# First pair of graphs projected in fp32 from the landed buffers; the second pair's projections moved into slot 0; another order of transfers

**Profile.** One profiled execution on the slowest core, in us unless ns is written; L12 is line 12 of the kernel. 1 busy time (PEld: TensorE's weight loads), 2 busy tenths in 40 slices (PEclk: granted clock), 3 DMA queues, 4 the chain that ended last, 5 costly groups with the idle time before them and its releaser, 6 DMA issues.

```text
span 288.5 us, 6305 instructions; the slowest of 8 cores (284.3 to 288.5 us)
## 1 busy us (share of the span) xinstructions
PE 264.8 (92%) x1924; PEld 194.0 (67%) x1924; DVE 231.5 (80%) x705; ACT 214.1 (74%) x623; POOL 141.7 (49%) x281
## 2 busy tenths in 40 slices
PE   7897999999999999999999999998999999767860
PEld 6684777778777787777777665554666677545640
DVE  2858679788697898978877659885898999989873
ACT  2377787778767688688788746789778886787864
POOL 1141061360732836327058586438366657276875
PEclk9999899999999999999999999999999999999997
DMA  6899666000000000000031333063231131412313
GB/s 174 197 268 280 227 202 280 0 3 1 2 1 2 0 2 1 3 0 2 0 76 36 57 57 73 0 75 76 40 70 36 37 39 37 78 36 56 126 67 117
DMA packets 31170, 20.47 MB, mean 71 GB/s; under 512 B 26144, under 2 KB 27296, under 8 KB 30752
## 3 DMA queue, kind: packets, MB, share of 16 engines
q1 hardware_dynamic: 31136, 20.06, 28.2%
HBM read 11.67 MB, written 2.10 MB: 48 GB/s over the span
## 4 chain that ended last, share of the span: by engine, by line
issue 26%; PE 25%; POOLq 18%; POOL 13%; DVE 7%; DMA 6%; SPq 2%; ACT 2%; ACTq 0%; DVEq 0%
PE bank L88 13%; DMA a_xt<-in_xt 6%; POOLq L882 4%; POOLq L363 3%; POOLq L361 3%; POOL s_x L366 3%; POOL n_shift L884 2%; PE bank L1359 2%; PE bank L1369 2%; POOL n_y L1489 2%; POOL a_w_raw L1457 2%; POOLq L877 2%; PE bank L774 2%; POOLq L345 2%; POOLq L365 2%
## 5 line engine op out<-in xcount | busy, mean ns | idle before, releaser
L434 ACT ACTIVATE bank<-bank,a_negmax 128x128 f32<-128x128 f32 x128 | 44.3, 354 | 12.5 <-DVE a_negmax L562 12.4
L344 POOL TENSOR_TENSOR a_gate<-a_exp_adj,s_adj 128x256 f32<-128x256 f32 x8 | 6.6, 821 | 73.6 <-ACT a_exp_adj L427 73.6
L574 DVE SCALAR_TENSOR_TENSOR a_prob<-bank,a_weight,a_gate 128x128 f32<-128x128 f32 x128 | 36.0, 344 | 1.1
L88 PE MATMUL bank<-a_xt_hi,a_w_hi 128*128 128x256 f16 x128 | 35.8, 279 | 0.0
L88 PE MATMUL bank<-a_xt_lo,a_w_hi 128*128 128x256 f16 x128 | 35.6, 278 | 0.0
L88 PE MATMUL bank<-a_xt_hi,a_w_lo 128*128 128x256 f16 x128 | 35.4, 276 | 0.0
L774 PE MATMUL bank<-a_w_out,a_ctx_t 128*128 128x256 f32 x128 | 30.9, 384 | 0.0
L434 ACT ACTIVATION_READ_ACCUMULATOR bank<-bank,a_negmax 128x1 f32 x128 | 28.2, 220 | 0.0
L562 DVE TENSOR_REDUCE a_negmax<-bank 128x4 f32<-128x512 f32 x32 | 20.6, 684 | 7.9 <-PE bank L736 7.6
L774 PEld LDWEIGHTS bank<-a_w_out,a_ctx_t 128*128 128x128 f32 x128 | 23.5, 193 | 3.4 <-issue 0.3
L890 ACT ACTIVATE s_x<-n_y,n_shift,n_rstd 128x256 f32<-128x256 f32 x41 | 24.1, 594 | 1.1 <-POOL n_shift L884 1.1
(11 more groups left out here) (202 smaller groups left out, 784.4 us busy)
## 6 DMA issues: line engine op xcount, KB each, us to landing
a_xt<-in_xt SPq DMA_DIRECT2D x8, 256.0 KB, 15.1
s_x<-in_x SPq DMA_DIRECT2D x2, 1024.0 KB, 15.2
result<-s_x SPq DMA_DIRECT2D x7, 256.0 KB, 2.4
a_w_raw<-in_w_qkv SPq DMA_DIRECT2D x3, 512.0 KB, 7.2
s_adj_t<-in_adj_t SPq DMA_DIRECT2D x1, 1024.0 KB, 14.5
s_adj<-in_adj SPq DMA_DIRECT2D x1, 896.0 KB, 14.1
a_w_out<-in_w_out SPq DMA_DIRECT2D x1, 512.0 KB, 16.8
b_w_in<-in_w SPq DMA_DIRECT2D x1, 512.0 KB, 12.0
```

The costliest lines, as they stand in the source:

```text
L88: last = nc.tensor.matmul(dst, left[a][kt], right[b][kt], start=i == 0, stop=i == len(passes) - 1)
L434: last = nc.scalar.activation(block, block, ACT.Exp, bias=self.negmax[s][:, c:c + 1], accum_out=self.rowsum[s][:, c:c + 1])
L574: last = nc.vector.scalar_tensor_tensor(out=self.prob[s][:, c, :], in0=self.ps_score[s][:, c * N:(c + 1) * N], scalar=self.weight[s][:, c: ...
```

**Timings so far.**

- time before, median of 3 runs: 290.03 us (289.61 to 290.21)
- the profiled execution: 290.8 us; span 288.5 us (core 7, the slowest)
- spans of the cores: 284.8, 285.0, 284.5, 287.6, 285.1, 284.3, 284.9, 288.5 us
- busy, core 7: PE 264.8 us (92%), DVE 231.5 (80%), ACT 214.1 (74%), POOL 141.7 (49%)

**Computes.**

```python
qkv = (x @ W_qkv).reshape(B, N, HEADS, 3, DIM_HEAD)
q, k, v = (jnp.transpose(qkv[..., i, :], (0, 2, 1, 3)) for i in range(3))
dots = jnp.einsum('bhid,bhjd->bhij', q, k) * scale
attn = jax.nn.softmax(dots, axis=-1) * LA
attn = attn + LG * adj + LD * jnp.exp(-dist)      # dist is adj too
out = jnp.einsum('bhij,bhjd->bhid', attn, v)
return out @ W_out + b_out
...
x = _layernorm(x + _L0_gnn_ref(x, nodemask, adj, adj, L0_gnn_W_qkv, L0_gnn_W_out, L0_gnn_b_out), axis=-1)
x = _layernorm(x + _L1_gnn_ref(x, adj, L1_gnn_W), axis=-1)
x = _layernorm(x + _L2_gnn_ref(x, adj, ...), axis=-1)
x = _layernorm(x + _L3_gnn_ref(x, adj, L3_gnn_W, L3_gnn_a), axis=-1)
```

**Modification.** Pair 0 is projected by fp32 products straight from the landed `xt` and `w_raw`, without scales and halves; Q and K are loaded in halves, one for each piece. Seven identity products stand ahead of it (before: 17 at four places, and two more ahead of the first scores). The magnitudes, scales and halves of Q, K and pair 1 are made beside the projections and scores of pair 0; those of V come after the first context and its halves in slot 1. Pair 1's four Q and K pieces are all projected in slot 0; before, two of them were made ahead of it. The transfers are issued in another order: the first two graphs' mask rows and `adj` ahead of V, `adj` in three parts, `xt[2]` and `xt[3]` ahead of `b_out`, `w_out` and `x`. Steps that prepare the weights of later layers are moved by a slot or so, with some norm roots of layer 1 at its end. Left out of the diff below are semaphore counts that follow from these, and the moves of the later layers but for the first.

```diff
--- before.py
+++ after.py
...
@@ -190,26 +190,31 @@
 
     m, r = divmod(g, 2)
     last = PAIRS_OF_GRAPHS - 1
+    if g == 0:
+        return None, (1, QA), (1, KA), (1, QB), (1, KB)
...
 A_COLUMNS, B_COLUMNS, ALL_COLUMNS = slice(0, INNER // 2), slice(INNER // 2, INNER), slice(0, INNER)
-WEIGHT_ORDER = [(Q, A_COLUMNS), (Q, B_COLUMNS), (K, A_COLUMNS), (K, B_COLUMNS), (V, ALL_COLUMNS)]
-
-PIECES_AT_START = [(0, QA), (0, QB), (0, KA), (0, KB), (1, QA), (1, KA), (0, V0)]
+WEIGHT_ORDER = [(Q, A_COLUMNS), (K, A_COLUMNS), (Q, B_COLUMNS), (K, B_COLUMNS), (V, ALL_COLUMNS)]
+
+LOADED_PARTS = [(Q, A_COLUMNS), (Q, B_COLUMNS), (K, A_COLUMNS), (K, B_COLUMNS), (V, ALL_COLUMNS)]
+
+WHOLE = 1
+PIECES_AT_START = [(0, QA), (0, QB), (0, KA), (0, KB), (0, V0)]
 PIECE_ORDER = PIECES_AT_START + [piece for g in range(G) for piece in pieces_beside(g) if piece]
 
 
 X, W, W1, W2A, W2B, W3 = range(6)
-RUN_ORDER = [(X, 0), (W, Q), (W, K), (X, 1), (W, V), (X, 2)]
+RUN_ORDER = [(W, Q), (W, K), (X, 1), (W, V), (X, 2)]
 RUNS_AT_START = len(RUN_ORDER)
...
@@ -285,20 +291,23 @@
     def sync(self, sp):
         sh, d = self.sh, self.sh.dram
         sp.dma_start(self.xt[:, 0], d["xt"][0]).then_inc(self.xt_loaded[0], 16)
-        for i in range(3):
-            sp.dma_start(self.w_raw[:, i], d["w_qkv"][:, i]).then_inc(self.w_loaded[i], 16)
-            if i == 0:
-
+        for i in range(4):
+            part, columns = LOADED_PARTS[i]
+            sp.dma_start(self.w_raw[:, part, :, columns], d["w_qkv"][:, part, :, columns]).then_inc(self.w_loaded[i], 16)
+            if i == 1:
                 for s in range(2):
                     sp.dma_start(self.mask_u8[64 * s:64 * s + G, :], d["nodemask"]).then_inc(self.mask_loaded, 16)
         sp.dma_start(self.xt[:, 1], d["xt"][1]).then_inc(self.xt_loaded[1], 16)
-        sp.dma_start(self.mask_rows_u8[:], d["nodemask"].unsqueeze(0).to_broadcast([N, G, N])).then_inc(self.mask_rows_loaded, 16)
         sp.dma_start(sh.adj[:, 0:2, :], d["adj"][:, 0:2, :]).then_inc(self.adj_loaded[0], 16)
+        sp.dma_start(self.mask_rows_u8[:, 0:2, :], d["nodemask"][0:2, :].unsqueeze(0).to_broadcast([N, 2, N])).then_inc(self.mask_rows_loaded[0], 16)
+        sp.dma_start(self.w_raw[:, V], d["w_qkv"][:, V]).then_inc(self.w_loaded[4], 16)
+        sp.dma_start(self.mask_rows_u8[:, 2:G, :], d["nodemask"][2:G, :].unsqueeze(0).to_broadcast([N, G - 2, N])).then_inc(self.mask_rows_loaded[1], 16)
+        sp.dma_start(self.xt[:, 2], d["xt"][2]).then_inc(self.xt_loaded[2], 16)
+        sp.dma_start(sh.adj[:, 2:4, :], d["adj"][:, 2:4, :]).then_inc(self.adj_loaded[1], 16)
+        sp.dma_start(self.xt[:, 3], d["xt"][3]).then_inc(self.xt_loaded[3], 16)
         sp.dma_start(self.b_out[:], d["b_out"].unsqueeze(0).to_broadcast([128, D])).then_inc(self.out_loaded, 16)
+        sp.dma_start(self.w_out[:], d["w_out"]).then_inc(self.out_loaded, 16)
         sp.dma_start(sh.x[:, 0:G // 2, :], d["x"][:, 0:G // 2, :]).then_inc(sh.x_loaded[0], 16)
-        sp.dma_start(self.w_out[:], d["w_out"]).then_inc(self.out_loaded, 16)
-        sp.dma_start(self.xt[:, 2], d["xt"][2]).then_inc(self.xt_loaded[2], 16)
-        sp.dma_start(self.xt[:, 3], d["xt"][3]).then_inc(self.xt_loaded[3], 16)
 
...
@@ -334,17 +343,18 @@
     def make_gate(self, pool, m):
 
         nc, p = self.nc, m % 2
+        if m < 2:
+            pool.wait_ge(self.mask_rows_loaded[m], 16)
+            pool.drain()
+        nc.gpsimd.tensor_copy(self.mask_rows[:], self.mask_rows_u8[:, 2 * m:2 * m + 2, :])
         pool.wait_ge(self.exp_adj_done, m + 1)
-        if m == 0:
-            pool.wait_ge(self.mask_rows_loaded, 16)
-            pool.wait_ge(self.tables, 1)
 
         wait(pool, self.attn, 4 * (m - 1))
         gate = self.gate[p][:]
         nc.gpsimd.tensor_tensor(gate, self.exp_adj[:], self.sh.adj[:, 2 * m:2 * m + 2, :], ALU.add)
         pool.drain()
-        nc.gpsimd.tensor_copy(self.mask_rows[:], self.mask_rows_u8[:, 2 * m:2 * m + 2, :])
-        pool.drain()
+        if m == 0:
+            pool.wait_ge(self.tables, 1)
         nc.gpsimd.tensor_tensor(gate, gate, self.mask_rows[:], ALU.mult)
         pool.drain()
...
@@ -416,11 +425,15 @@
             first = 0 if c in (QA, KA) else HEAD_PAIRS // 2
             part = Q if c in (QA, QB) else K
             dst = (self.q_t, self.k_t)[part][p][:, first:first + HEAD_PAIRS // 2, :].rearrange("p c n -> p (c n)")
-        nc.scalar.mul(dst, src[:], self.back[m % 3][:, part:part + 1]).then_inc(self.proj_sb, 1)
+        if m < WHOLE:
+            nc.scalar.mul(dst, src[:], SCALE if part == Q else 1.0).then_inc(self.proj_sb, 1)
+        else:
+            act.wait_ge(self.back_done, m + 1 if m > WHOLE or part == V else m)
+            nc.scalar.mul(dst, src[:], self.back[m % 3][:, part:part + 1]).then_inc(self.proj_sb, 1)
 
     def exp_of_adj(self, act, m):
         nc = self.nc
-        if m < 2:
+        if m < 3:
             act.wait_ge(self.adj_loaded[m], 16)
 
         wait(act, self.gate_done, m)
...
@@ -453,28 +466,41 @@
 
     def sum_v(self, act):
 
-        act.wait_ge(self.w_loaded[V], 16)
+        act.wait_ge(self.w_loaded[4], 16)
         self.nc.scalar.activation(self.w_hi[:, V].bitcast(BF16), self.w_raw[:, V], ACT.Abs, accum_out=self.w_most[:, V:V + 1]).then_inc(self.v_summed, 1)
 
     def scalar_start(self, act):
-        self.copy_x_hi(act, 0)
-        for part, columns in WEIGHT_ORDER[:4]:
-            self.copy_w_hi(act, part, columns)
-        self.copy_piece(act, 0, QA)
+        for c in (QA, QB, KA):
+            self.copy_piece(act, 0, c)
+        self.copy_w_hi(act, *WEIGHT_ORDER[0])
+        self.exp_of_adj(act, 0)
+        self.copy_piece(act, 0, KB)
+        self.copy_x_hi(act, 1)
+        self.exp_scores(act, 0, 0)
+        self.exp_scores(act, 0, 1)
+        self.copy_w_hi(act, *WEIGHT_ORDER[1])
+        self.copy_piece(act, 0, V0)
+        self.copy_w_hi(act, *WEIGHT_ORDER[2])
+        self.copy_w_hi(act, *WEIGHT_ORDER[3])
+
+    def scalar_first(self, act):
+        self.copy_prob_t(act, 0, 0)
+        self.copy_prob_t(act, 0, 1)
+        self.exp_scores(act, 1, 0)
+        self.copy_piece(act, 1, QA)
+        self.exp_scores(act, 1, 1)
+        self.copy_piece(act, 1, KA)
+        self.copy_ctx(act, 0)
         self.sum_v(act)
-        self.exp_of_adj(act, 0)
-        self.copy_piece(act, 0, QB)
-        self.copy_piece(act, 0, KA)
-        self.copy_x_hi(act, 1)
-        self.copy_piece(act, 0, KB)
-        self.copy_w_hi(act, *WEIGHT_ORDER[4])
-        self.exp_scores(act, 0, 0)
-        self.copy_piece(act, 1, QA)
-        self.exp_scores(act, 0, 1)
-        self.copy_piece(act, 1, KA)
-        self.copy_piece(act, 0, V0)
+        self.copy_piece(act, 1, QB)
+        self.copy_piece(act, 1, KB)
+        self.exp_of_adj(act, 1)
+        self.copy_x_hi(act, 2)
 
     def scalar(self, act, g, beside=lambda stage: None):
+        if g == 0:
+            self.scalar_first(act)
+            return
         m, r = divmod(g, 2)
         pieces = pieces_beside(g)
...
@@ -483,6 +509,8 @@
         if pieces[0]:
             self.copy_piece(act, *pieces[0])
         self.copy_prob_t(act, g, 1)
+        if g == 1:
+            self.copy_w_hi(act, *WEIGHT_ORDER[4])
         if g in self.uppers:
             self.uppers[g](act)
         beside(0)
...
@@ -601,7 +629,8 @@
         self.nc.vector.reciprocal(self.rdeg[:], self.deg[:]).then_inc(self.rdeg_done, 1)
 
     def magnitude_w(self, dve, i):
-        dve.wait_ge(self.w_loaded[i], 16)
+        for half in (2 * i, 2 * i + 1):
+            dve.wait_ge(self.w_loaded[half], 16)
         self.nc.vector.tensor_reduce(self.w_most[:, i:i + 1], self.w_raw[:, i], op=ALU.max, axis=AX.XY,
                                      apply_absolute_value=True).then_inc(self.w_most_done, 1)
 
...
@@ -628,47 +657,55 @@
         nc.vector.scalar_tensor_tensor(out=self.w_lo[:, part, :, columns], in0=self.w_raw[:, part, :, columns], scalar=self.w_inverse[:, part:part + 1],
                                        in1=self.w_hi[:, part, :, columns], op0=ALU.mult, op1=ALU.subtract).then_inc(self.w_ready, 1)
 
-    def vector_start(self, dve, chain):
+    def make_tables(self, dve):
+
         nc = self.nc
-        self.magnitude_x(dve, 0)
-        self.largest_x(dve, 0)
-        self.scale_x(dve, chain, 0)
-        self.magnitude_w(dve, Q)
-        self.copy_x_lo(dve, 0)
-        self.largest_w(dve, Q)
-        self.scale_w(dve, chain, Q)
-        self.scale_back(dve, 0, slice(Q, Q + 1))
-        self.magnitude_w(dve, K)
-        self.copy_w_lo(dve, 0)
-        self.largest_w(dve, K)
-        self.scale_w(dve, chain, K)
-        self.scale_back(dve, 0, slice(K, K + 1))
-        for number in range(1, 4):
-            self.copy_w_lo(dve, number)
-        self.magnitude_x(dve, 1)
-
         dve.wait_ge(self.mask_turned, 1)
         nc.vector.tensor_scalar(self.row_lambda[:], self.ps_prob_t[0][:, 0:G], LAMBDA, None, ALU.mult)
```

(171 more changed lines are left out.)

**Forecast.** TensorE bounds the kernel, shifting it with slot 1's start: scores 5 to 6 us earlier, part given back, gain 2 to 3 us undisturbed, maybe 5 on core 7; about 4 in all, 285.8 us, range 283.2 to 288.8.

**Outcome.** The kernel now needs 7.8% more time.

The changed kernel took 312.09 us (median of 4, 310.63 to 313.66) against 290.12 us for the kernel before (median of 4, 289.61 to 291.70), 22 us more. The ratio is 1.0782, interval 1.0705 to 1.0860. Its profiled execution took 312.5 us, span 310.8 us.

What follows compares the result with a forecast made beforehand.

Steps and rivals of the forecast that it cites:

- 0.44 us more a piece: Pair 0 on TensorE: an fp32 piece costs about 1.73 us against 1.29 split; six cost 2.6 us more.
- let the whole kernel shift with the start of slot 1: TensorE busy without pause from about 36 to 240 us, so the kernel shifts with slot 1's start.
- strongest way to the other side: Slots 0 and 1: added halves and softmax on VectorE and ScalarE set the pace; about 290.8 us; chance of slower 0.05.
- The first step: Start, pair 0 without split: first scores at about 13.6 us instead of 19.94, 5 to 6 us earlier.
- the second: Start of slot 1 at 29 to 30 us, a gain of 2 to 3 us on an undisturbed core.
- the moved pieces: Slot 0: two pieces of pair 1 that filled the wait for the first softmax now come after it.
- the cold stretch: Slot 0: TensorE idles some 3 us at the first softmax and may run the next work cold; unpriced.
- The fp32 V piece in slot 1: Slot 1: V1 in fp32 too; an fp32 piece costs about 1.73 us against 1.29 split.
- the halves in slots 0 and 1: Slots 0 and 1 hold the halves of Q, K and V besides the softmax; if pace-setting, about 290.8 us.
- The gain of the slowest core: Core 7 loses its wait for the third pair's input (until 25.88 us) and may gain 5 us.

**Why the prediction was wrong.**

**The main cause of the 22 us is TensorE's clock.** In the changed kernel's profile the granted clock fell from 1.00 to 0.81 at about 11 us, during the fp32 products of the first pair, on all eight cores, and came back between 160 and 180 us. In between TensorE is busy without a pause, so eleven slots took 120.2 us instead of 100.3 on core 0; the start up to them took 5.1 us more, part of it by the same clock, and the end as long as before. The prediction took the fp32 products as 0.44 us more a piece and nothing else, and let the whole kernel shift with the start of slot 1, so that the later slots would keep their pace; that is the step that failed. Its strongest way to the other side (VectorE and ScalarE setting the pace of slots 0 and 1, 290.8 us) comes near the executions at full clock (291.47 and 291.93 us), but has nothing of the 22 us.

The new instructions themselves don't cost 20 us. The kernel before meets the same clock in some executions, and nine of these ten took 311.0 to 313.4 us, as long as the changed kernel (310.6 to 313.7 us). At full clock the changed kernel took 291.5 and 291.9 us beside 289.5 us. What the change did is make the lowered clock frequent: 6 of 8 executions against 10 of 37, and in the comparison itself 4 of 4 against 0 of 4; that none of the four of the kernel before met it was partly luck.

**What makes it frequent** was tried from both sides. With 16 fp32 products at the start of the kernel before, in place of two identity products and with nothing else changed, all 5 executions had cores with the lowered clock and the time was 317.84 us; the kernel before beside it had them in 7 of 21. With the changed kernel's fp32 products replaced by four bf16 ones each, TensorE equally busy, none of 10 had them (291.88 us). With the fp32 products kept but without the seven warming products ahead of them, none of 6 had them (292.34 us), and none of 10 in a variant of that with the weights' preparation put back (289.77 us). So in the changed kernel it took both, the fp32 products and the warming products ahead of them. That the warming products act by bringing TensorE to full clock earlier (from 5.4 to 6.9 us instead of 7.8 to 10.9 us) is the likely reading, and isn't shown by itself. Neither is needed everywhere: the kernel before, without fp32 products in its projections, has the lowered clock in 10 of 37 executions, and no trace shows what brings it on there. It is a matter of chance in the changed kernel too: repeated on another occasion the changed kernel had it in 2 of 4 executions (310.68 and 311.66 us) and not in the other two (291.47 and 291.93 us). What decides within one kernel from one execution to the next stays open; so does the smallest number of fp32 products that does it.

The Trainium skill, page "TensorE: Matmul & The Clock Gate", Part 1, describes a peak-current limiter that takes a whole die to 13/16 of the clock, 1.95 GHz, and depends on the data. The level agrees (13/16 is 0.8125, the trace has 0.81). What the page says of the data concerns the operands' values, which no run here varied by themselves; the runs varied the type. Two things do not agree: the cores that lost the clock were often one pair (with the 16 fp32 products added, cores 2 and 3 had means of 0.897 and 0.893, cores 0 and 4 0.993 and 0.990), not a die, and the kernel before runs the same dense slots, from 60 to 80 us for example, on eight cores at 1.00. The measurement decides.

**The order itself gains nothing in the end, even without the clock of 0.81.** The forecast was the first scores at 13.6 us and slot 1 at 29 to 30 us. The first step held (14.65 us on core 5 in the first profile, 13.5 to 14.6 us in an execution without lowered cores); the second did not on most cores. On core 4, which had no clock of 0.81 in any of these three traces, us:

| | before | changed, no warming | and preparation back |
|---|---|---|---|
| first turn of graph 0 (slot 0) | 24.88 | 20.10 | 20.23 |
| first turn of graph 1 (slot 1) | 32.13 | 32.21 | 32.32 |
| first turn of graph 2 (slot 2) | 41.30 | 41.77 | 41.88 |
| second turn of graph 2 | 43.04 | 44.95 | 45.06 |
| span | 285.1 | 288.8 | 286.8 |

- A head start of 4.8 us stands at slot 0 and is gone at slot 1. Two pieces of the second pair (2 x 1.31 us by the chain of the kernel before) used to fill the wait for the first softmax; now TensorE idles 3.2 us there and does them afterwards. Behind the idle time the granted clock is 0.50, its level of 1.2 GHz: here the stretches of core 4 without warming around it,

```profile
15.00:20.00 5.00, 2.66 (x18) 1.23 (x14) 4.51 (x14) 3.98 (x18) 1.59 (x3) 1.00 1.03 257
20.00:22.00 2.00, 1.12 (x7) 0.91 (x8) 1.93 (x7) 2.00 (x5) 0.00 (x0) 0.85 0.95 306
22.00:24.00 2.00, 2.00 (x15) 1.58 (x16) 0.12 (x1) 1.02 (x2) 0.00 (x0) 0.50 1.04 327
24.00:26.00 2.00, 2.00 (x21) 1.66 (x18) 1.09 (x2) 0.36 (x3) 0.93 (x1) 0.80 0.94 326
```

  and the turn and the scores that ran in it,

```profile
21.51 1.12 PE L809 MATMUL bank<-s_ident,a_prob 128*128 128x128 f32 x4 [0.79 <-DVE a_prob L602]
22.56 0.61 PE L794 MATMUL bank<-a_minus_big,a_select 64*128 64x512 bf16 x2
22.96 1.91 PE L798 MATMUL bank<-a_k_t,a_q_t 64*128 64x128 f32 x16
```

  against 0.66, 0.39 and 1.05 us for the same instructions at full clock, 1.5 us in all. Slot 0, from its first turn to that of slot 1, grew from 7.25 to 12.11 us. The prediction had named the moved pieces and the cold stretch, and put no price on the stretch.
- Where TensorE kept its full clock behind the idle time, slot 1 came as forecast. In the execution of the changed kernel that took 291.47 us, the clock of cores 2 and 6 stayed at 1.00, and that of the other six fell. Here are the starts of slot 1 and the spans of cores 6 and 3:

```profile
29.83 0.62 PE L809 MATMUL bank<-s_ident,a_prob 128*128 128x128 f32 x4
...
core 6: 285.8 us, clock 0.992
```

```profile
33.42 0.62 PE L809 MATMUL bank<-s_ident,a_prob 128*128 128x128 f32 x4
...
core 3: 289.7 us, clock 0.978
```

  On core 6 slot 0 took 10.62 us, the 7.26 us of the kernel before plus 2.6 for the two pieces and 0.7 around the turns of the magnitudes that now close it; slot 1 began 2.1 us earlier than in the kernel before (31.89 us). The waits of the next two points ate that too: the span is 285.8 us against 284.9. On core 3 slot 0 took 13.31 us, so the stretch at half clock cost it 2.7 us.
- The fp32 V piece in slot 1 costs 0.4 us, as forecast; the lower half of V's weights, moved into slot 1, comes 1.3 us late for slot 2. The prediction had the halves in slots 0 and 1 only as a risk.
- The moved preparation of the later layers' weights lays another 1.3 us (layer 3's magnitudes in slot 8) and 0.5 us (layer 2's in slot 10) on TensorE. The prediction put it at nothing. With those steps put back both waits were gone and the kernel took 289.77 instead of 292.34 us.

On core 4 the loss up to the second turn of graph 2 and these two waits, 1.9 + 1.3 + 0.5 = 3.7 us, are the difference of the spans (288.8 - 285.1).

**The gain of the slowest core** (forecast at 5 us, from its late third input) could not show in the comparison: the slowest core was one with the lowered clock. In the changed kernel's trace at full clock the wait for that input is gone, but the slowest core still took 289.7 us against 288.5 us. Part of the gain shows with the warming products left out and the preparation put back: by the medians of the executions beside each other without lowered cores, the fastest core lost 2.0 us (286.7 against 284.7) and the slowest only 0.5 us (288.0 against 287.5).

**What to carry to other kernels.**

Where TensorE is the limit for most of the span, the granted clock is worth more than any rearranged start: read it for each core and each execution before reading anything else, and treat a run of fp32 products early on all cores as something that may cost far more than its own columns (here 20 us, in 6 of 8 executions). Where one kernel's executions fall into two groups, compare within each group, and count how often each comes. Work that seems to be in the way at the start may be filling a wait; moving it out leaves the wait, adds the work behind it, and here let the clock fall in between on six of eight cores. A wait of VectorE's preparation steps on a TensorE-bound slot shows only in TensorE's waits of that slot, so cost every moved step against the slot that receives it.

**What the runs showed of the hardware.**

- The granted clock has a level of 0.81 besides full and half. Once a core was at it, it stayed there for some 160 us in the changed kernel, until between 160 and 180 us, though TensorE remained fully busy afterwards too (20.00 of 20 us busy from 180 to 200 us at a clock of 1.00). In one execution of the kernel before (329.36 us) four cores had a mean of 0.81 over the whole span.
- It comes by pairs of cores in all 21 executions that had it: one of the four pairs (0 and 1, 2 and 3, 4 and 5, 6 and 7) in 11, two of them in 6, three in 2, all eight cores in 2.
- fp32 products behave differently in this from bf16 ones, four for each, that keep TensorE as busy at the same place: 0 of 10 executions with bf16, 6 of 8 with fp32 over both occasions.
- At the start the granted clock of the profile doesn't tell the whole: without warming products it reads 1.00 on core 4 from 4 to 8 us, while the records of the fp32 products come 0.427 us apart, and 0.216 us later.
- A start-up without warming products cost little: 292.34 us without them against 291.47 and 291.93 us with them in two executions without lowered cores, a difference of under 1 us between two occasions.
